# Attention values by halves of the queries, and four buffers for the expert weights

**Trace summary.** How to read it: one execution, slowest core, us unless ns; L and a number is a source line. 1 busy time by engine, 2 the same in 40 slices (tenths; PEclk the granted TensorE clock), 3 DMA queues, 4 the chain that set the end, 5 groups by cost and what they waited for, 6 DMA issues and landing times. The chain is left out here.

```text
span 2279.6 us, 46120 instructions
## 1 busy us (share of the span) xinstructions
PE 2193.0 (96%) x13698; PEld 1894.6 (83%) x13699; DVE 1430.2 (63%) x3461; ACT 1439.1 (63%) x3612; POOL 937.5 (41%) x940
## 2 busy tenths in 40 slices
PE   5999999999999999999999989989999999999998
PEld 3888888888888888888888877878888888888887
DVE  5677777777777777777777666653344444456665
ACT  4777777777787787777778764343345555544443
POOL 3444454444454454445444411377400000077764
PEclk9999999999999999999999999999999999999999
DMA  4222323323332332232232331375333333356663
GB/s 127 75 73 72 101 69 83 101 62 81 97 83 66 95 97 74 74 98 72 78 101 64 107 111 48 133 253 185 113 96 105 104 104 105 97 150 171 143 167 79
DMA packets 184369, 234.41 MB, mean 103 GB/s; under 512 B 20337, under 2 KB 141042, under 8 KB 184306
## 3 DMA queue, kind: packets, MB, share of 16 engines
q1 hardware_dynamic: 164098, 192.16, 29.6%
q0 software_dynamic: 20208, 41.44, 7.0%
HBM read 89.87 MB, written 93.32 MB: 80 GB/s over the span
## 5 line engine op out<-in xcount | busy, mean ns | idle before, releaser
L1029 POOL TENSOR_TENSOR kq_all<-shared_result,kq_all 128x512 fp32r<-128x512 f32 x192 | 247.5, 1289 | 405.5 <-ACT kq_all L556 400.5
L1023 POOL TENSOR_TENSOR shared_result<-gate_hidden,wq_in 128x512 f32<-128x512 f32 x192 | 250.2, 1303 | 223.0 <-DMA wq_in<-rope_s 197.4
L385 PE MATMUL bank<-kq_all 128*128 128x512 f32 (+3 forms) x1536 | 326.2, 336 | 12.0 <-POOL kq_all L1029 11.8
L358 PE MATMUL bank<-rows_T,shared_w_split 128*128 128x512 f32 x1152 | 316.1, 410 | 5.8 <-DVE shared_w_split L768 5.8
L563 ACT ACTIVATE probs<-bank,neg_max 128x512 f32<-128x512 f32 (+3 forms) x512 | 267.8, 530 | 72.2 <-DVE neg_max L774 69.7
L768 DVE TENSOR_TENSOR pT<-bank,pT 128x512 fp32r<-128x512 f32 (+3 forms) x512 | 230.5, 481 | 114.4 <-ACT pT L556 113.6
L411 PEld LDWEIGHTS bank<-pT,v_split 128*128 128x128 f32 x1536 | 242.7, 189 | 50.0 <-DVE pT L768 15.9
L572 ACT ACTIVATE probs<-probs,row_inv 128x512 f32<-128x512 f32 (+3 forms) x512 | 265.8, 560 | 13.6 <-DVE row_inv L782 12.9
L411 PE MATMUL bank<-pT,v_split 128*128 128x512 f32 (+3 forms) x1536 | 266.4, 323 | 1.6 <-DVE pT L768 1.2
L556 ACT ACTIVATE pT<-bank 128x512 fp32r<-128x512 f32 (+3 forms) x512 | 201.7, 434 | 105.0 <-PE bank L397 102.1
L385 PEld LDWEIGHTS bank<-kq_all 128*128 128x128 f32 x1536 | 238.7, 192 | 33.8 <-issue 18.1
(11 more groups left out here) (166 smaller groups left out, 4081.0 us busy)
## 6 DMA issues: line engine op xcount, KB each, us to landing
wq_in<-rope_s SPq DMA_DIRECT2D x384, 128.0 KB, 2.3
expert_rows<-filler SPq DMA_DIRECT2D x136, 128.0 KB, 2.0
rows_T<-expert_rows SPq DMA_DIRECT2D x136, 128.0 KB, 2.0
expert_results<-e_y SPq DMA_DIRECT2D x136, 128.0 KB, 1.7
x_in<-_attn_hidden_states_dram SPq DMA_DIRECT2D x16, 512.0 KB, 4.1
x_res<-_attn_hidden_states_dram SPq DMA_DIRECT2D x16, 512.0 KB, 5.5
out_dram<-yn SPq DMA_DIRECT2D x16, 512.0 KB, 3.5
xn<-wkv_in SPq DMA_DIRECT2D x16, 512.0 KB, 3.0
```

The source lines that it names most:

```text
L358: mm = pe.matmul(bank[:], w[:, a, k, head * D:(head + 1) * D], xnT[:, c, k, :], start=(n == 0), stop=(n == 3 * KC - 1))
L385: pe.matmul(bank[:, c0:c0 + keys], kq[:, p % 2, 1 + h, a, i * P:(i + 1) * P], kq[:, p % 2, 0, c, 0:keys], start=(n == 0), stop=False)
L1023: pool.tensor_tensor(roped[:, r, :], rope_c[:, r, :], rope_swapped[:, r, :], ALU.add).then_inc(rope_sum, 1)
L1029: pool.tensor_tensor(kq[:, parity, j, LO, :], roped[:, r, :], kq[:, parity, j, HI, :].bitcast(F32), ALU.subtract).then_inc(kq_lo, 1)
```

**Old kernel.**

| what | value |
|---|---|
| median of 3 runs | 2284.48 us (2283.93 to 2285.23) |
| the profiled execution | 2281.53 us, its span 2279.6 us |
| TensorE matmul busy (PE) | 2193.0 us, 96% of the span |
| weight loads busy (PEld) | 1894.6 us, 83% |
| VectorE, ScalarE, GpSimd busy | 1430.2, 1439.1, 937.5 us (63%, 63%, 41%) |
| mean granted TensorE clock | 0.991 of full speed |
| values matmuls, line 411 | 1536, widths 512, 384, 256 and 128 |

**Reference program.**

```python
x = x + layernorm(attention(layernorm(x)))      # out projection Wo inside
x = x + layernorm(ffn(layernorm(x)))
# attention: rope, softmax(q k' / sqrt(128)) with a causal mask, 2 query heads per key head
# ffn: (silu(x w1') * (x w2')) w3'  +  sum over the top 2 experts of gate * (silu(h1) * h2) w3_e'
```

**Modification.** A values pass is no longer one head with all 512 queries, but half of the queries of both heads (first queries 256 to 511, then 0 to 255). `o_ps` holds two heads of 256 queries, `oT` is split by these halves, and the out projection takes the two query tiles of a half with both heads. The order in which the normalised result is written, tiles 2 and 3 first, follows it. On ScalarE the high part of `pT` for unit 0 stands before the exponentials of unit 2, and for the second pair of a sequence that of unit 2 stands earlier; on VectorE the matching low part and some statistics change places. In the routing phase the weights go through four buffers (two of them the memory of the sorting sums, free once `named` is signalled), the loads are issued in another order, and ScalarE's high part of a weight stands behind the SiLU and the hidden high part of its step, not before them.

```diff
+HALF_TILE = (2, 0)
+HALF_PIECES = (PIECE0[4], PIECES)
...
+        def by_head(bank):
+            return bank[:].rearrange("p (h t) -> p h t", h=2)
+        def half_of(turned, part, k):
+            return turned[:, part, :, HALF_TILE[k] * P:(HALF_TILE[k] + 2) * P]
...
-                pe.wait_ge(pT_lo, (pair + 1) * PIECES - 1 + h)
+                first_tile = HALF_TILE[k]
+                pe.wait_ge(pT_lo, pair * PIECES + HALF_PIECES[k])
...
-                for j in range(NT):
+                last_key = first_tile + 1
+                for j in range(last_key + 1):
+                    q0 = max(j - first_tile, 0) * P
                     for m, (a, c) in enumerate(PASSES):
-                        mm = pe.matmul(o_ps[:, j * P:T], v_s[:, a, j, p * D:(p + 1) * D], pT[:, c, h, j, j * P:T],
-                                       start=(j == 0 and m == 0), stop=(j == NT - 1 and m == 2))
+                        mm = pe.matmul(by_head(o_ps)[:, :, q0:2 * P], v_s[:, a, j, p * D:(p + 1) * D],
+                                       pT[:, c, :, j, first_tile * P + q0:(first_tile + 2) * P],
+                                       start=(j == 0 and m == 0), stop=(j == last_key and m == 2))
...
+                for i in range(HALF_TILE[k], HALF_TILE[k] + 2):
+                    for h in range(2):
+                        for m, (a, c) in enumerate(PASSES):
+                            mm = pe.matmul(y_ps[i // 2][:, (i % 2) * C:(i % 2 + 1) * C],
+                                           oT[:, a, h, i * P:(i + 1) * P], wo_s[:, c, 2 * p + h, :],
...
             def pT_high(b, p, u):
-                if u < 2:
-                    wait_if_any(act, o_full, (b * NP + p) * 2 - 1 + u)
+                if u in (0, 2):
+                    wait_if_any(act, o_full, (b * NP + p) * 2 - 1 + u // 2)
...
                     normalise(b, p, 1)
+                    pT_high(b, p, 0)
                     exponentials(b, p, 2)
                     kq_next(0)
-                    pT_high(b, p, 0)
...
                         exponentials(b, p, 3)
+                        pT_high(b, p, 2)
+                        normalise(b, p, 3)
...
+                    pT_low(b, p, 0)
                     inverse(b, p, 2)
-                    pT_low(b, p, 0)
...
+                    if p == 2 and not first:
+                        x2_statistics(b - 1, (2,))
+                    pT_low(b, p, 1)
+                    if p == 2 and not first:
+                        x2_statistics(b - 1, (3,))
+                    inverse(b, p, 3)
                     if p == 0 and not last:
                         ln_statistics(b + 1, (1, 2, 3))
-                    if p == 2 and not first:
-                        x2_statistics(b - 1, (2, 3))
-                    pT_low(b, p, 1)
-                    inverse(b, p, 3)
...
-                if m == split_at and not last:
-                    work.split_x_high(act, j + 1, 1 - q, nth + q)
                 work.silu(act, j, m)
                 work.high(act, j, m)
+                behind(m)
+                if m == split_at and not last:
+                    work.split_x_high(act, j + 1, 1 - q, nth + q)
...
-            wait_if_any(sp, low, n - 1)
-            sp.dma_start(shape(stage[:, n % 2, :]), src).then_inc(loaded[n % 2], 16)
+            wait_if_any(sp, low, n - count + 1)
+            sp.dma_start(shape(stages[n % count]), src).then_inc(loaded[n % count], 16)
...
+        stages = [stage[:, n] for n in range(2)] + [a[:].rearrange("p t e -> p (t e)") for a in sums]
...
+                elif j == SPLIT:
+                    sp.wait_ge(named, 1)
+                    load_w(sp, numbers[2:5])
+                    load_rows(3)
                     shared.store(sp, j - 1)
+                    load_w(sp, numbers[5:6])
+                    load_rows(4)
+                    load_w(sp, numbers[6:8])
+                    load_rows(5)
+                    load_w(sp, numbers[8:11])
+                    load_rows(6)
...
-                shared.scalar(act, j, q, nth, False, last, 4, lambda m: split_high(act, to_split(j, m)))
+                shared.scalar(act, j, q, nth, False, last, 4, behind=lambda m: split_high(act, to_split(j, m)))
```

More of the change, by code:

```diff
@@ L398, in transposes, with values @@
                 mm.then_inc(pT_full, 1)
-            def values(b, p, h):
-                n = b * NH + 2 * p + h
+            def values(b, p, k):
+                n = b * NH + 2 * p + k
                 pair = b * NP + p
-                pe.wait_ge(pT_lo, (pair + 1) * PIECES - 1 + h)
+                first_tile = HALF_TILE[k]
+                pe.wait_ge(pT_lo, pair * PIECES + HALF_PIECES[k])
                 if p == 0:
@@ L408, in values, with out_projection @@
                 wait_if_any(pe, oT_lo, n)
-                for j in range(NT):
+                last_key = first_tile + 1
+                for j in range(last_key + 1):
+                    q0 = max(j - first_tile, 0) * P
                     for m, (a, c) in enumerate(PASSES):
-                        mm = pe.matmul(o_ps[:, j * P:T], v_s[:, a, j, p * D:(p + 1) * D], pT[:, c, h, j, j * P:T],
-                                       start=(j == 0 and m == 0), stop=(j == NT - 1 and m == 2))
+                        mm = pe.matmul(by_head(o_ps)[:, :, q0:2 * P], v_s[:, a, j, p * D:(p + 1) * D],
+                                       pT[:, c, :, j, first_tile * P + q0:(first_tile + 2) * P],
+                                       start=(j == 0 and m == 0), stop=(j == last_key and m == 2))
                 mm.then_inc(o_full, 1)
-            def out_projection(b, p, h):
-                n = b * NH + 2 * p + h
+            def out_projection(b, p, k):
+                n = b * NH + 2 * p + k
                 pe.wait_ge(oT_lo, n + 1)
[L419 to L427, removed]
+                if p == 0:
+                    wait_if_any(pe, yn_ready if k else yn_half, b)
+                for i in range(HALF_TILE[k], HALF_TILE[k] + 2):
[3 more added lines that the diff above has]
+                                           oT[:, a, h, i * P:(i + 1) * P], wo_s[:, c, 2 * p + h, :],
+                                           start=(p == 0 and h == 0 and m == 0 and i % 2 == 0),
+                                           stop=(p == NP - 1 and h == 1 and m == 2), skip_group_check=True)
                 mm.then_inc(y_full, 1)
@@ L585, in pT_high, with oT_high @@
                 hi.then_inc(pT_hi, 1)
-            def oT_high(b, p, h):
-                n = b * NH + 2 * p + h
+            def oT_high(b, p, k):
+                n = b * NH + 2 * p + k
                 act.wait_ge(o_full, n + 1)
                 wait_if_any(act, y_full, n - 1)
-                high_part(oT[:, HI, h, :], o_ps[:]).then_inc(oT_hi, 1)
+                high_part(half_of(oT, HI, k), by_head(o_ps)).then_inc(oT_hi, 1)
             def kq_high(pair, parity, j):
@@ L623, in y_apply @@
                     ap = normalised(yn[:, i, :], y_of(i), y_rstd, y_shift, i)
+                    if i == NT - 1:
+                        ap.then_inc(yn_half, 1)
                     if i == NT // 2 - 1:
-                        ap.then_inc(yn_half, 1)
-                    if i == NT - 1:
                         ap.then_inc(yn_ready, 1)
@@ L686, in work @@
                     if p == 1 and not first:
-                        y_apply(b - 1, (0, 1))
+                        y_apply(b - 1, (2, 3))
                     if before:
@@ L692, in work @@
                     if p == 1 and not first:
-                        y_apply(b - 1, (2, 3))
+                        y_apply(b - 1, (0, 1))
                     if p == 1 and not first:
@@ L703, in work @@
                         kq_next(1)
-                    normalise(b, p, 3)
+                        normalise(b, p, 3)
                     v_next(0)
@@ L708, in work @@
                         early_high(0)
-                    pT_high(b, p, 2)
+                    if p != 1 or first:
+                        pT_high(b, p, 2)
                     if p == 2 and not last:
@@ L752, in _ @@
             unit(2)
-            y_apply(B - 1, range(NT))
+            y_apply(B - 1, (2, 3, 0, 1))
             unit(3)
@@ L791, in pT_low, with oT_low @@
                              pT[:, HI, h, 0:i + 1, cols]).then_inc(pT_lo, 1)
-            def oT_low(b, p, h):
-                n = b * NH + 2 * p + h
+            def oT_low(b, p, k):
+                n = b * NH + 2 * p + k
                 dve.wait_ge(oT_hi, n + 1)
-                low_part(oT[:, LO, h, :], o_ps[:], oT[:, HI, h, :]).then_inc(oT_lo, 1)
+                low_part(half_of(oT, LO, k), by_head(o_ps), half_of(oT, HI, k)).then_inc(oT_lo, 1)
             def rotate(pair, j, parity, unit, bank):
@@ L1196, in high, with scalar @@
             act.activation(h_s[:, m % 2, HI, :], hidden, ACT.Copy).then_inc(h_hi, 1)
-        def scalar(act, j, q, nth, first_, last, split_at, between=lambda m: None, keep_before=None):
```

(45 more changed lines are left out.)

**After the run.** The edit saved 1.7% of the run time.

The changed kernel takes 2244.78 us (median of 4 runs, 2243.24 to 2246.95) against 2284.2 us, a ratio of 0.9831 with a 95% interval of 0.9819 to 0.9842: 39 us faster. The forecast was 2262 us, in a range of 2243 to 2279 us: the direction holds and the time lies in the range, 2 us from its edge, but the gain is 1.8 times as large as forecast.

What follows compares the result with a forecast made beforehand. The prediction took TensorE to set the pace in the attention stage. Gains of 12 + 7 + 6 = 25 us, less 3 us for new waits, took 2284.2 us to about 2262 us, range 2243 to 2279 us.

Steps and rivals of the forecast that it cites:

- The prediction's step for the values passes: Attention stage, values passes: at the out projection's 0.47 ns per column, 0.19 us less per pair, 12 us over 64 pairs.
- The prediction's step for pT's moves: Attention stage: pT's steps earlier on ScalarE and VectorE take back about a third of the transposes' 20.6 us wait, 7 us.
- The strongest way to the slower side: Attention stage: shorter second values pass no longer covers pT's work, 0.5 us more per pair, about 2298 us; slower 0.06.
- The 3 us taken off for new waits: Whole kernel: 3 us deducted from the summed gain of 25 us for waits the change might newly cause.
- The routing phase: Down projection waits 17.2 us for hidden rows; four buffers and weight copies behind the SiLU should return about 6 us.

**Why the prediction was right in direction and too small.**

**The main cause.** The change is faster because two of its parts work only together. TensorE sets the pace of the attention phase. The values passes by halves of the queries make its work shorter, and the earlier steps of pT let it use that time; these steps are ScalarE's high part and VectorE's low part of a unit's transposed softmax values, and they free the PSUM bank for the transposes of the next unit. With the changed routing phase in all of them, the kernels took:

| values passes | pT's steps late | pT's steps early |
|---|---|---|
| by heads | 2273.7 us (worked out: 2284.2 less the routing phase's 10.5) | 2264.4 us |
| by halves | 2281.3 us | 2244.8 us |

The early steps alone gain 9.3 us, the halves alone lose 7.6 us, and both gain 28.9 us. The routing phase adds 10.5 us (2255.3 us with it put back to two buffers, 2244.8 us with four), and 28.9 + 10.5 is the 39.4 us measured. The traces, one execution of each kernel, show the same pattern without a worked-out cell: the attention phase ends at 1396.6 us in the kernel before, at 1388.7 with the early steps alone, at 1408.5 with the halves alone and at 1371.2 us with both.

**Why the halves pay at all.** They shorten TensorE's work in two ways. The first is the width of the matmuls. A pair of heads streams 7,680 columns either way. Before, 6 of its 24 values matmuls were 128 wide and 6 were 384 wide; now 12 of 18 are 512 wide and 6 are 256 wide. From start to start in a pass, a 128-wide and a 384-wide matmul took 95 and 176 ns on average before, together 35 ns more than the 236 ns of one 512-wide matmul now, though the columns are the same. Over 384 of them that makes 13.4 us. Splitting each 256-wide matmul of the changed kernel in two of 128, with nothing else changed, cost 27.3 us of the kernel's time and 89 ns of TensorE's for each split. A 256-wide one takes 115 ns in the changed kernel, and a 128-wide one 103 ns in the one with the split: half of the columns for nine tenths of the time. The Trainium skill's page "TensorE: Matmul & The Clock Gate", section "Back-to-back issue gap", says that in a stream of weight loads and matmuls the spacing is set by both, and gives about 81 ns for 128 columns and about 131 ns for 512. For 128 columns these traces come near it (four transposes take 0.36 us, 90 ns each), for 512 they do not: the 236 ns measured here decide.

The second way is a wait that the list of waits hardly shows (1.2 us, once). The first pass of a pair by heads needs the low part of unit 4, the last unit of the pair's softmax; the first pass by halves does not. In the kernel before, VectorE wrote that unit, in two blocks, while TensorE was at the projection ahead of the pass. The lines are TensorE's and VectorE's there, then VectorE's in the changed kernel, where the projection starts at 654.39 us and the pass at 655.86 us, with VectorE still at these blocks:

```profile
713.02 1.64 PE L358 MATMUL bank<-rows_T,shared_w_split 128*128 128x512 f32 x6
714.60 2.11 PE L411 MATMUL bank<-pT,v_split 128*128 128x512 f32 x12
```

```profile
714.06 0.73 DVE L768 TENSOR_TENSOR pT<-bank,pT 128x256 fp32r<-128x256 f32 x2
```

```profile
655.56 0.74 DVE L785 TENSOR_TENSOR pT<-bank,pT 128x256 fp32r<-128x256 f32 x2
```

Of 62 first passes of the kernel before, 60 start 50 to 60 or 130 to 140 ns after the first of the two blocks ends. The projection ahead takes 1.62 us on average there and 1.47 us in the changed kernel, the pass's first matmul 0.33 and 0.23 us: 15 us in all. With the values put back by heads both are long again (1.62 and 0.34 us), with the split matmuls both stay short (1.47 and 0.23 us), so it is the order by halves and not the width that takes them away. No run made this change alone.

**The prediction's step for the values passes** took 0.47 ns per column from the out projection for the new passes, 0.19 us less per pair, 12 us in all. The mechanism is right and the size too small. The passes fell by 20.3 us in all, of which 13.4 us are the wide matmuls and 6.3 us the late first matmul of the first pass. That 12 us is near the widths' part is luck: the old passes, as read, held 0.1 us of the wait for unit 4, and the new ones took 0.46 ns per column and not 0.47. The step left out the neighbours. The scores behind a pass take 0.05 us less when it does not end with 128-wide matmuls (6.4 us over 126 passes; the scores as a whole fell by 5.2 us). And it left out the wait for unit 4, which also drew out the projection ahead of the first pass by 9.0 us; over all projections of keys and queries 5.5 us of that remained.

**The prediction's step for pT's moves** allowed 7 us, a third of the transposes' listed wait of 20.6 us, as a term that adds to the others. Alone the moves are near that, 9.3 us, but as a term that adds it was of the wrong kind. With unit 0's steps alone put back, the changed kernel took 22.2 us more; with all steps put back, 36.5 us more. The moves cannot be read off the waits of the kernel before, because the need for them arises with the change: the second values pass, between the transposes of units 0 and 1, shrinks from 1.85 to 1.05 us, and that time hid the work on unit 0.

**The strongest way to the slower side** was that this pass no longer covers the work on pT, 0.5 us per pair, for about 2298 us. The mechanism is real, and the earlier steps are what keeps it off. With the halves and the late steps TensorE started unit 1's transposes late in all 64 pairs (in one of them 0.29 us behind the scores' last matmul in place of 0.07), 19 us in all, and that kernel took 2281.3 us; in the changed kernel it did so in none. The prediction named both sides and did not see that the change's own reordering decides between them.

**The 3 us taken off for new waits** were too few in one place: the scores waited 10.5 us more for GpSimd's low parts of keys and queries, since TensorE now asks for them sooner. The transposes' listed wait fell by 13.4 us, so the two nearly cancel.

**The routing phase** was given 6 us and brought 10.5. There the size was off: only the listed waits of the down projection were counted, 17.2 us, and a third of them. Before, ScalarE waited 9.3 us for a weight ahead of a SiLU, and TensorE 6.1 us behind it. Its next twelve matmuls took 2.9 us where 1.6 are usual: the granted clock was 0.50 from 1486 to 1489 us, after TensorE had been busy for 0.5 us of the 6 us ahead of it, so the stall also cost clock. How the gain divides between the four buffers, the order of the loads and the copies put behind the SiLU was not tried.

That the measured time lies in the range is thus in part luck: the forecast adds terms that do not add, and its range passes the measured time by only 2 us.

**What to carry to other kernels.**

On an engine that sets the pace, count matmuls by width and not columns alone: two heads' diagonal blocks cost 89 ns less in one 256-wide matmul than in two of 128, at equal columns. Ask as well which input a block needs last: the first pass by heads stood behind VectorE's last unit for 15 us in all. When a block on that engine gets shorter, list which work of other engines it covered, and move that work first: here the shorter passes without the move lost 8 us, and with it won 20. Waits listed in the old profile do not tell what a reordering is worth beside a change that shortens the path: here the transposes' listed wait was 20.6 us, and the same moves were worth 9.3 us alone and 36.5 us beside the halves.

**What the runs showed of the hardware.**

A stall can hide in a trace that lists no wait: with the halves and the late steps of pT, 26 us of late starts beyond the listed waits stood between one matmul and the next, and only the starts showed them. In the kernel before, the 15 us behind VectorE's last unit showed only as a longer projection and a longer first matmul. And the stalls at the end of the attention phase cost more than their own length. The stretches of the changed kernel around them (us; busy time and instructions of PE, PEld, DVE, ACT, POOL; granted clock, DMA share, GB/s):

```profile
1290.00:1294.00 4.00, 3.70 (x28) 3.12 (x26) 2.64 (x12) 3.42 (x9) 1.97 (x2) 1.00 0.95 258
1294.00:1299.00 5.00, 1.56 (x8) 1.02 (x7) 3.15 (x7) 4.03 (x13) 3.22 (x5) 0.80 0.81 286
1299.00:1305.00 6.00, 6.00 (x22) 4.68 (x21) 1.74 (x6) 2.08 (x7) 0.97 (x2) 0.59 0.00 2
1305.00:1310.00 5.00, 4.94 (x39) 4.29 (x38) 2.76 (x6) 5.00 (x12) 0.00 (x0) 1.00 0.00 2
```

From 1294 us on TensorE was busy for 1.56 of 5 us, and in the next 6 us, though it was busy throughout, the granted clock was 0.59 on average, mostly at the lower of its two levels (1.2 and 2.4 GHz): the first values pass there took 3.98 us in place of 2.46.
